# A conditioned two-layer FFN on one core: f made transposed, x loaded by feature range, and the work spread differently over the engines

## The chip, the cores and the metric

The kernel runs on one core of a Trainium2 chip. The metric is the device time of one execution in microseconds (us), lower is better; of several runs the median is given.

## The reference

The input `x` has 64 samples of 32 rows and 512 columns: 2048 rows of 512. Two layers add to it in turn.

```python
# layer 0: cond (per sample: session weights, erf-GELU, time mask), then an int4 FFN with bias
h = gelu(einsum('bct,bch->bht', x * cmask, W_sess[session]) + b_sess[session])
c = (einsum('bht,hs->bst', h, W2) + b2) * tmask
x = x + (c.astype(float16) @ dequantize(qweight, qzeros, scales) + bias)
# layer 1: base linear with a low-rank adapter per sample, then a linear with routed low-rank experts
y = x @ base_weight.T + base_bias + (x @ A[adapter].T) @ B[adapter].T
H = y @ W.T + b
z = y @ A1
weights = soft_top2(softmax(0.5 * H[odd rows, :8] / max|H| + 0.5 * (z @ LiMEs.T)[odd rows] / max|.|))
x = x + H + (z * (repeat(weights, 2) @ LiMEs)) @ Bmat * 0.5
```

## The kernel before

The 2048 rows are 16 tiles (`NT`) of 128 rows; a tile holds four samples (`BT`) of 32 rows. 512 columns are four groups (`KC`) of 128. Semaphores are written by hand on every engine, so each engine's program is a fixed order.

*Prologue.* The layer's two linear maps are folded: G = base_weight.T @ W.T (`G_products`, L1053) and, for all 32 adapters, L = B.T @ W.T (`L`, L1081), which is stored in DRAM and gathered per tile by GpSimd (`gather_L`, L357). Products of float32 data are done as three float32r products of high and low halves; a "hi" copy is ScalarE's, the "lo" subtraction VectorE's. lora_A is loaded in one DMA (L256), transposed by PE (`A_transposes`) and kept in `AT`; lora_B's low halves are `lB_lo` (L651) on VectorE. PE's `constant_z_rows` (L1106) needs `bb_raw`, loaded behind lora_A and x1 in SP's queue.

*Per tile t, over all engines.* PE `hidden(t)` (16 small products), ScalarE `gelu(t)`, PE `cond(t)`, VectorE `make_c(t)` (bias, time mask, out of PSUM) and `c_transpose(t)` (32x32 blocks), PE `ffn_and_x1` (L1159), ScalarE `f_copy`, VectorE `f_bias` and `make_x1` (x + f, rows on partitions). `ffn_and_x1(t, u)` holds four 512-column float16 products of tile t in turn with four 128x128 float32 transposes of tile u's x1. ScalarE `x_hi` and VectorE `x_lo` take the transposed x1 out of PSUM. PE `h_and_z(t)` (L1186) multiplies it with `az`, the adapters' A of this tile's four samples, which SP copies out of `AT` by four DMAs (`fetch_az`, L274); there are three `az` buffers, and `fetch_az(t)` waits until `h_and_z(t - 3)` is done. Then come `h_transpose`, `h_to_z`, and `main(t)` (L1220): twelve products with G and two with the gathered L rows.

*Loop.* PE's tiles 6 to 15 run in `for n in range(S_MAIN, NT)`: in iteration n stand five products of `main`, `h_transpose(n-4)`, `h_to_z(n-5)`, two of `main`, `h_and_z(n-3)`, `cond(n)`, `ffn_and_x1(n-1, n-2)` and `hidden(n+1)`. VectorE adds a finished `main` to x (`add_main`). After the loop come the remaining `main`, the routing (a chain on VectorE and ScalarE, beside PE) and `delta(t)` for the 16 tiles, each added to x on VectorE and stored by SP in the order `FINISH`.

*SP's queue, in order.* ids, W, base_weight, quantised weights, lora_B, x0 (tiles 0, 1), lora_A, x1 (tiles 2, 3), `bb_raw` and small ones; after `z_columns` x2 (tiles 4 to 7), bias, Bmat, x3 (tiles 8 to 11); the stores of L's first half; `az` 0, x4 (tiles 12 to 15), `az` 1 to 15; the output.

Of the kernel before, what the change touches and what calls it, by code (L numbers as in the profile page):

```python
# [13 lines left out]
P = 128  # L14


def adaln_ffn_program(nc, x, sess_ids, seq_lens, lora_ids, chan_counts, W_sess, b_sess, W2, b2,
# [30 lines left out]
    with ExitStack() as ctx:  # L48
# [63 lines left out]


# [63 lines left out]
        names_dma = ["ids", "lora", "w2", "bsess_in", "W0", "W1", "fA", "li", "q", "qz", "sc", "bias", "lA", "Wb0", "Wb1", "Wb2", "Wb3", "bb",  # L177
                     "crow_in", "bz_in", "Bm", "lrow", "x0", "x1", "x2", "x3", "x4"] + [f"lB{m}" for m in range(KC)]
# [8 lines left out]
        s_len = sem("lengths_ready")  # L187
# [25 lines left out]
        s_zmm, s_fin, s_out = sem("delta_psum"), sem("out_ready"), sem("out_stored")  # L213
# [17 lines left out]
        def _(sp):  # L231
# [73 lines left out]
        def _(pool):  # L305
# [72 lines left out]

            def store_L(m):
# [1034 lines left out]
```

## Time and profile before

| | before |
|---|---|
| median of 3 runs | 178.53 us (178.42 to 181.17) |
| profiled execution, device time | 180.09 us |
| its span, first to last instruction | 178.3 us |
| mean granted TensorE clock | 0.988 |

The span is that of the recorded instructions; it lies 0.2 us under the median of the runs. Busy time leaves out the issuing of DMAs, which the timeline of an engine's queue (SPq, ACTq) shows. Matmuls overlap, so a matmul's mean duration is longer than its distance to the next.

### The profile page before, as it was taken

How to read it: one execution, taken by the hardware profiler on the slowest of the kernel's cores; microseconds unless marked ns; L12 is line 12 of the kernel's file. 1: busy time of each engine (PE TensorE's matmuls, PEld its weight loads, DVE VectorE, ACT ScalarE, POOL GpSimd, SP SyncE). 2: the span in 40 equal slices, each digit the busy share in tenths (PEclk: the TensorE clock that was granted, in tenths of full speed). 3: DMA queues.
4: the chain of work that ended last, by engine and by line, in shares of the span. 5: the costliest groups of instructions: out<-in, count | busy, mean ns of one | idle time of the engine just before them, and what ended most of it. 6: DMA issues, size and time to landing. Idle time of an engine off the chain costs nothing.

```text
span 178.3 us, 3920 instructions
## 1 busy us (share of the span) xinstructions
PE 169.6 (95%) x1269; PEld 117.4 (66%) x1269; DVE 134.1 (75%) x318; ACT 70.6 (40%) x165; POOL 69.6 (39%) x96
## 2 busy tenths in 40 slices
PE   6889999999999989699999999999999999999993
PEld 2758564665666756446675666667779868778881
DVE  4999999976598677467997968868564578866941
ACT  0481764463765464233664356535232401023000
POOL 7567823021354627825552851144042822420000
PEclk9999999999999999969999999999999999999999
DMA  3889950399477513975143256234113264562993
GB/s 109 283 280 230 258 179 7 137 286 324 169 239 244 197 47 96 299 215 157 53 170 105 66 180 177 61 78 161 48 36 130 74 207 166 186 209 104 380 342 115
DMA packets 25677, 30.34 MB, mean 170 GB/s; under 512 B 7466, under 2 KB 16810, under 8 KB 25658
## 3 DMA queue, kind: packets, MB, share of 16 engines
q1 hardware_dynamic: 21392, 18.81, 33.4%
q0 software_dynamic: 3648, 11.08, 19.8%
q10 hardware_dynamic: 618, 0.22, 0.5%
q8 instruction: 10, 0.16, 0.4%
q14 instruction: 9, 0.07, 0.1%
HBM read 19.34 MB, written 6.55 MB: 145 GB/s over the span
## 4 chain that ended last, share of the span: by engine, by line
PE 70%; DVE 18%; issue 3%; DMA 3%; ACT 2%; POOL 1%; ACTq 0%; DVEq 0%; POOLq 0%
PE ps_all L1229 24%; PE ps_all L1178 7%; PE ps_all L1090 7%; PE ps_all L1143 5%; PE ps_all L1203 4%; PE ps_all L1233 4%; PE ps_all L1155 4%; PE ps_all L1182 3%; PE ps_all L1201 3%; DMA WT<-L_dram,idx_l 3%; PE ps_all L1369 2%; DVE xT_all L604 2%; DVE f L604 2%; DVE pid_f L623 1%; ACT xT_all L423 1%
## 5 line engine op out<-in xcount | busy, mean ns | idle before, releaser
L1229 PE MATMUL ps_all<-G,xT_all 128*128 128x512 f32 x192 | 52.5, 406 | 0.0
L1229 PEld LDWEIGHTS ps_all<-G,xT_all 128*128 128x128 f32 x192 | 34.1, 189 | 10.8 <-issue 4.8
L341 POOL DMA_INDIRECT wsel<-in_L_cond_W_sess,idx_w x16 | 16.9, 1057 | 46.2 <-PE ps_all L1143 41.6
L604 DVE TENSOR_TENSOR xT_all<-ps_all,xT_all 128x512 fp32r<-128x512 f32 (+2 forms) x37 | 18.9, 510 | 11.5 <-ACT xT_all L423 10.6
L491 ACT ACTIVATE gel<-ps_all,bsess 128x256 f32<-128x256 f32 x64 | 25.2, 484 | 5.9 <-PE ps_all L1143 5.8
L353 POOL DMA_INDIRECT lz<-L_z_dram,idx_l x16 | 15.8, 987 | 23.9 <-PE ps_all L1216 22.4
L1178 PE MATMUL ps_all<-W,cT 128*128 128x512 f16 x64 | 22.1, 393 | 0.0
L423 ACT ACTIVATE xT_all<-ps_all 128x512 fp32r<-128x512 f32 (+1 forms) x36 | 16.3, 456 | 14.3 <-PE ps_all L1216 8.6
L604 DVE TENSOR_TENSOR x_all<-x_all,ps_all 128x512 f32<-128x512 f32 (+1 forms) x24 | 14.8, 662 | 9.1 <-PE ps_all L1369 6.0
L362 POOL DMA_INDIRECT WT<-L_dram,idx_l x16 | 15.8, 987 | 13.8 <-PE ps_all L1233 10.1
L423 ACT ACTIVATE f<-ps_all 128x512 f16<-128x512 f32 x16 | 9.5, 597 | 23.3 <-PE ps_all L1178 23.3
L1182 PE MATMUL ps_all<-ident,x_all 128*128 128x128 f32 x64 | 17.0, 280 | 0.2 <-DVE x_all L604 0.2
L1178 PEld LDWEIGHTS ps_all<-W,cT 128*128 128x128 f16 x64 | 6.2, 100 | 10.8 <-issue 7.4
L611 DVE SCALAR_TENSOR_TENSOR c<-ps_all,b2col,mask 128x512 f16<-128x512 f32 x16 | 11.9, 745 | 0.7 <-PE ps_all L1155 0.6
L1060 PE MATMUL ps_all<-WT,Wbs 128*128 128x512 f32 x48 | 12.1, 401 | 0.3 <-DVE Wbs L604 0.3
L1143 PE MATMUL ps_all<-x_all,wsel 32*64 32x256 f32 x256 | 11.4, 408 | 0.8 <-DVE zsum L604 0.4
L1233 PE MATMUL ps_all<-WT,xT_all 128*128 128x512 f32 x32 | 10.5, 408 | 1.7 <-DMA WT<-L_dram,idx_l 1.7
L1090 PE MATMUL ps_all<-WT,xT_all 128*128 128x512 f32 x48 | 12.0, 398 | 0.0
L604 DVE TENSOR_TENSOR x_all<-x_all,f 128x512 f32<-128x512 f32 x16 | 11.1, 695 | 0.1
L1155 PE MATMUL ps_all<-gel,W2s 64*32 64x256 f32 x256 | 11.0, 403 | 0.0
L423 ACT ACTIVATE hm<-ps_all 128x128 f32<-128x128 f32 x16 | 4.4, 278 | 15.9 <-PE ps_all L1203 13.6
L1060 PEld LDWEIGHTS ps_all<-WT,Wbs 128*128 128x128 f32 x48 | 8.7, 188 | 3.0 <-issue 1.2
(185 smaller groups left out, 267.4 us busy)
## 6 DMA issues: line engine op xcount, KB each, us to landing
out<-x_all SPq DMA_DIRECT2D x15, 256.0 KB, 2.4
x_all<-in_x SPq DMA_DIRECT2D x3, 1024.0 KB, 8.3
az<-AT SPq DMA_DIRECT2D x44, 64.0 KB
Wbs<-AT SPq DMA_DIRECT2D x20, 64.0 KB
x_all<-in_L_ffn_W SPq DMA_DIRECT2D x2, 512.0 KB, 4.4
x_all<-in_L_cond_base_weight SPq DMA_DIRECT2D x4, 256.0 KB, 6.7
x_all<-in_L_cond_lora_B_w SPq DMA_DIRECT2D x4, 256.0 KB, 6.7
x_all<-in_x SPq DMA_DIRECT2D x2, 512.0 KB, 8.0
```

Of the source, the lines that this page charges most:

```text
L341: nc.gpsimd.indirect_dma_start(wsel[:, u, :], None, W_sess.rearrange("s c h -> (s c) h"), bass.IndirectOffsetOnAxis(idx_w[:, t:t + 1], 0)) ...
L423: return nc.scalar.activation(dst, src, ACT.Copy)
L491: nc.scalar.activation(gel[:, j, :], ps[j][:, 0:TH], ACT.Gelu, bias=bsess[:, BT * t + j:BT * t + j + 1]).then_inc(s_gelu, 1)
L604: return nc.vector.tensor_tensor(o, a, bb_, op)
L1060: last = mm(G_bank[k][:, :], Wbs[:, a, j, k * P:(k + 1) * P], WT[:, c, j, :], start=j == 0 and q == 0, stop=j == KC - 1 and q == 2, skip_g ...
L1090: last = mm(ps_7[:, :], lBs[:, a, j, rows], WT[:, c, j, :], start=j == 0 and q == 0, stop=j == KC - 1 and q == 2)
L1143: last = mm(ps[j][HID * q:HID * (q + 1), 0:TH].rearrange("h (m e) -> h m e", e=2), wsel[rows, t % NW, :], x_all[rows, t, :].rearrange("c ( ...
L1155: last = mm(ps[q][C * g:C * (g + 1), TH:D].rearrange("s (j n) -> s j n", j=BT), W2s[half, :], gel[half, :, HID * g:HID * (g + 1)], start=T ...
L1178: last = mm(ps_f[:, :], cT, W16[:, c, :], start=c == 0, stop=c == KC - 1)
L1182: last = nc.tensor.transpose(ps_x[:, c * P:(c + 1) * P], x_all[:, u, c * P:(c + 1) * P], ident[:, :])
L1229: mm(dst, xT_all[:, t, a * KC + j, :], G[:, c, j, :], start=i == 0, stop=False, skip_group_check=True)
L1233: last = mm(dst, xT_all[:, t, NX - 1, :], L_rows[:, t % NW, i - NP, :], start=False, stop=i == NP + 1, skip_group_check=True)
```

## The change

f is written transposed: PE's `ffn(t)` takes the weights as the stationary operand and c as the moving one, 16 products of 128 columns, so x1 is made with features on partitions and PE's transposes of x1 are gone. For that, x is loaded a second time by feature range (`load_by_range`, four DMAs for a tile; tiles 0 to 3 together in four DMAs as "xr") and turned by VectorE's 32x32 transposes (`x_transpose`). The features get another order (32-wide ranges interleaved), which the loads of lora_A, the copies of base_weight and the dequantised weights follow; lora_A is loaded by 16 DMAs, the bias as a column by four and spread by GpSimd. x3 is loaded again later, as its place first holds x by range. Since x is no more there by rows, the identity is added to G by four products and `main` yields x1 + H; ScalarE copies it out (`main_copy`), and four of the last sums are ScalarE's too. ScalarE reads c out of PSUM with its bias (`c_copy`), VectorE only masks it. `lB_lo` goes to GpSimd. The low-rank results (`ps_z`, `ps_hT`, `ps_l48`) lie in banks 4 and 6, no longer beside `hidden`'s, and PE's waits for that sharing are gone.

The diff, cut to its core:

```diff
-        ps_f, ps_x, ps_7 = ps[5], ps[6], ps[7]
+        ps_f, ps_7 = ps[5], ps[7]
         W_bank = ps[0:4]
-        A_bank = [ps_x, ps_7, ps_x, ps_x]
+        A_bank = [ps[6], ps_7, ps[6], ps[6]]
         G_bank = ps[4:8]
         ids_f = ps[4][:, 0:4 * NB].rearrange("p (i n) -> p i n", i=4)
         bs_psum, d2 = ps[0][:, P:P + NB], ps[0][:, P + NB:P + NB + KC * NE]
-        main_bank = [ps[i] for i in (7, 7, 7, 7, 7, 0, 7, 1, 2, 3, 4, 0, 7, 5, 1, 2)]
+        main_bank = [ps[i] for i in (7, 7, 7, 7, 7, 0, 7, 1, 2, 4, 3, 0, 7, 5, 1, 2)]
...
+        z_bank = [ps[4], ps[6]]
 
         def ps_z(t):
-            return ps[2 + t % 2][:, TH:D].rearrange("p (j s r) -> p j s r", s=2, r=RK)
+            return z_bank[t % 2][:, 0:TH].rearrange("p (j s r) -> p j s r", s=2, r=RK)
 
         def ps_hT(t):
-            return ps[2 + t % 2][:, TH:TH + P]
+            return z_bank[t % 2][:, TH:TH + P]
 
         def ps_l48(t):
-            return ps[2 + (t + 1) % 2][:, TH + P:TH + P + ZW]
+            return z_bank[(t + 1) % 2][:, TH + P:TH + P + ZW]
...
+        BY_ACT = [8, 10, 12, 13]
+        by_dve = [t for t in FINISH if t not in BY_ACT]
+        finished = {t: (s_finA, BY_ACT.index(t) + 1) if t in BY_ACT else (s_fin, by_dve.index(t) + 1) for t in range(NT)}
...
-            sp.dma_start(lA_raw, lora_A.rearrange("a r d -> (a r) d").rearrange("(m p) d -> p m d", p=P)).then_inc(dma["lA"], 16)
+            for m in range(KC):
+                for g in range(P // C):
+                    sp.dma_start(lA_raw[:, m, :].rearrange("p (k g i) -> p g k i", g=P // C, i=C)[:, g],
+                                 lora_A.rearrange("a r d -> (a r) d")[m * P:(m + 1) * P, g * P:(g + 1) * P].rearrange(
+                                     "p (k i) -> p k i", i=C)).then_inc(dma["lA"], 16)
...
+            for k in range(KC):
+                sp.dma_start(bias_col[:, k:k + 1],
+                             bias16_in.rearrange("(g k i a) -> k g i a", g=P // C, i=C, a=1)[k]).then_inc(dma["bias"], 16)
...
+            for g in range(P // C):
+                sp.dma_start(x_all[C * g:C * (g + 1), 8:12, :].rearrange("c t (j n) -> c (t j) n", n=P),
+                             x[0:4 * BT, :, P * g:P * (g + 1)].rearrange("b c n -> c b n")).then_inc(dma["xr"], 16)
             load_x("x2", 4, 8)
             sp.wait_ge(s_deq, 1)
-            sp.dma_start(bias16[:, :], row(bias16_in).to_broadcast([P, D])).then_inc(dma["bias"], 16)
             sp.dma_start(bm_raw, Bmat.unsqueeze(0).to_broadcast([BT, R32, D])).then_inc(dma["Bm"], 16)
-            load_x("x3", 8, 12)
...
+            def load_by_range(t):
+
+                sp.wait_ge(s_lo, t - 3)
+                for g in range(P // C):
+                    sp.dma_start(x_by_range(t)[C * g:C * (g + 1), :].rearrange("c (j n) -> c j n", n=P),
+                                 x[BT * t:BT * (t + 1), :, P * g:P * (g + 1)].rearrange("j c n -> c j n")).then_inc(s_xr[t % 4], 16)
...
+            load_by_range(4)
+            load_by_range(5)
+            sp.wait_ge(s_xtr, 4)
+            load_x("x3", 8, 12)
             for t in range(NAZ, NT):
                 fetch_az(t)
+                if t + 3 < NT:
+                    load_by_range(t + 3)
...
+            def lB_lo(m):
+                rows = slice(m * P, (m + 1) * P)
+                pool.wait_ge(s_lBhi, m + 1)
+                nc.gpsimd.tensor_tensor(lBs[:, 1, :, rows].rearrange("p j (a r) -> p j a r", r=RK),
+                                        lB_raw[m].rearrange("p a j r -> p j a r"),
+                                        lBs[:, 0, :, rows].rearrange("p j (a r) -> p j a r", r=RK).bitcast(F32),
+                                        ALU.subtract).then_inc(s_lBlo, 1)
+
+            for m in range(KC):
+                lB_lo(m)
+            pool.wait_ge(s_deq, 1)
+            pool.wait_ge(dma["bias"], 16 * KC)
+            nc.gpsimd.tensor_copy(bias16[:, :].rearrange("p (k c) -> p k c", k=KC),
+                                  bias_col[:, :].unsqueeze(2).to_broadcast([P, KC, P])).then_inc(s_bias, 1)
 
...
+            def c_copy(t):
+                act.wait_ge(s_cond, t + 1)
+                if t == 0:
+                    act.wait_ge(dma["w2"], 16 * 3)
+                else:
+                    act.wait_ge(s_cT, t)
+                nc.scalar.activation(c16[:, 0, :].rearrange("p (q n) -> p q n", q=2), ps_c, ACT.Identity, bias=b2col[:, :]).then_inc(s_cc, 1)
+
+            def main_copy(t):
+                act.wait_ge(s_main, t + 1)
+                copy(x_all[:, t, :], main_bank[t][:, :]).then_inc(s_evac, 1)
...
+            def x_transpose(t):
+                if t < 4:
+                    dve.wait_ge(dma["xr"], 16 * (P // C))
+                else:
+                    dve.wait_ge(s_xr[t % 4], 16 * (P // C) * (t // 4))
+                nc.vector.transpose(x_all[:, t, :].rearrange("p (k j c) -> p j k c", k=KC, j=BT),
+                                    x_by_range(t).rearrange("p (j k c) -> p j k c", k=KC, j=BT)).then_inc(s_xtr, 1)
 
             def make_x1(t):
                 dve.wait_ge(s_b16, t + 1)
-                dve.wait_ge(dma[in_group(t)], 16)
+                dve.wait_ge(s_xtr, t + 1)
...
+            def make_c(t):
+                dve.wait_ge(s_cc, t + 1)
+                dve.wait_ge(s_mask, t + 1)
+                tt(c16[:, 0, :], c16[:, 0, :], mask16[:, :], ALU.mult).then_inc(s_c16, 1)
...
+                if j == KC - 1:
+                    pe.wait_ge(s_const, 3)
                 for k in range(KC):
                     if j == 0 and k == 2:
                         pe.wait_ge(s_fA, 1)
                     for q, (a, c) in enumerate(pairs):
                         last = mm(G_bank[k][:, :], Wbs[:, a, j, k * P:(k + 1) * P], WT[:, c, j, :],
-                                  start=j == 0 and q == 0, stop=j == KC - 1 and q == 2, skip_group_check=True)
+                                  start=j == 0 and q == 0, stop=False, skip_group_check=True)
                     if j == KC - 1:
+                        last = mm(G_bank[k].rearrange("p (g k i) -> p k g i", g=P // C, i=C)[:, k], ident16,
+                                  ident16.rearrange("p (g i) -> p g i", i=C), start=False, stop=True, skip_group_check=True)
                         last.then_inc(s_Gp, 1)
 
             def z_columns():
...
-                    pe.wait_ge(s_c16, t)
-                if t == 5:
-                    pe.wait_ge(s_zsum, 1)
-                if t >= 6:
-                    pe.wait_ge(s_hTlo, t - 4)
-                    pe.wait_ge(s_zsum, t - 3)
-                    pe.wait_ge(s_zc, t - 5)
+                    pe.wait_ge(s_cc, t)
...
+            def ffn(t):
+
+                pe.wait_ge(s_cT, t + 1)
+                if t == 0:
+                    pe.wait_ge(s_deq, 1)
+                    pe.wait_ge(s_Gz, 2)
+                    pe.wait_ge(s_Lz, 1)
+                else:
+                    pe.wait_ge(s_f16, t)
+                for k in range(KC):
+                    for c in range(KC):
                         cT = cT16[:, t % 2, :].rearrange("p (q m e) -> p q e m", q=2, e=2)[:, c // 2, c % 2]
-                        last = mm(ps_f[:, :], cT, W16[:, c, :], start=c == 0, stop=c == KC - 1)
-                        if c == KC - 1:
...
+                        last = mm(ps_f[:, k * P:(k + 1) * P], W16[:, c, k * P:(k + 1) * P], cT, start=c == 0, stop=c == KC - 1)
+                last.then_inc(s_ffn, 1)
...
-                pe.wait_ge(s_gelu, min(BT * max(t + 3, min(t + 4, 5)) + 1 + t % 2, BT * NT))
...
-            pe.wait_ge(s_c16, NT)
-            main(5, 0, 7)
-            pe.wait_ge(s_cz, 1)
-            main(10, 0, 4)
-            ffn_and_x1(NT - 1, NT - 2)
+            pe.wait_ge(s_cc, NT)
+            main(5, 0, 5)
+            ffn(NT - 1)
             h_transpose(NT - 4)
             h_to_z(NT - 5)
             h_and_z(NT - 3)
-            main(5, 7, 7)
-            main(10, 4, 4)
-            ffn_and_x1(None, NT - 1)
+            main(5, 5, 9)
+            main(10, 0, 5)
             h_transpose(NT - 3)
             h_to_z(NT - 4)
             h_and_z(NT - 2)
+            main(10, 5, 3)
             pe.wait_ge(s_evac, 5)
             main(6, 0, 7)
```

## Rows read from the trace of the kernel before

**Rows 1.** The page's busy time of each engine, share of the span and instructions.

```profile
PE 169.6 (95%) x1269; PEld 117.4 (66%) x1269; DVE 134.1 (75%) x318; ACT 70.6 (40%) x165; POOL 69.6 (39%) x96
```

**Rows 2.** The chain that ended last, its share of the span by engine.

```profile
PE 70%; DVE 18%; issue 3%; DMA 3%; ACT 2%; POOL 1%; ACTq 0%; DVEq 0%; POOLq 0%
```

**Rows 3.** PE's timeline in a steady tile: start us, us, engine line op, count.

```profile
100.70 0.39 PE L1178 MATMUL ps_all<-W,cT 128*128 128x512 f16 x1
100.92 0.27 PE L1182 MATMUL ps_all<-ident,x_all 128*128 128x128 f32 x1
...
101.68 0.38 PE L1178 MATMUL ps_all<-W,cT 128*128 128x512 f16 x1
...
102.19 0.72 PE L1143 MATMUL ps_all<-x_all,wsel 32*64 32x256 f32 x16
...
105.40 0.56 PE L1201 MATMUL ps_all<-az,xT_all 128*128 128x128 f32 x4
...
108.06 0.71 PE L1143 MATMUL ps_all<-x_all,wsel 32*64 32x256 f32 x16
```

**Rows 4.** SP's queue, timeline from 48 to 100 us: start us, us, count.

```profile
48.94 0.60 SPq L233 DMA_DIRECT2D x_all<-in_x  x1
...
61.04 8.79 SPq L279 DMA_DIRECT2D az<-AT  x8
...
90.65 8.81 SPq L279 DMA_DIRECT2D az<-AT  x8
```

**Rows 5.** Lines 278, 279, 299: durations ns min/median/max, first and last start us.

```profile
L278 SPq TENSOR_LOAD <-lora_i x64: 262/266/855, 43.4 to 127.5; - x64
...
L279 SPq DMA_DIRECT2D az<-AT x44: 493/494/1056, 44.7 to 128.2; - x44
...
L299 SPq DMA_DIRECT2D out<-x_all x16: 332/332/482, 162.9 to 175.8; - x16
```

**Rows 6.** Waits of SP's queue: us in total, times, longest us.

```profile
SPq L278 <- PE ps_all L1203: 5.3, 5, 1.2
```

**Rows 7.** Loads ahead of 26 us: line 244, issue, landing, PE's wait, packets 15:18, 2:9.

```profile
L244 SPq DMA_DIRECT2D x_all<-in_L_cond_lora_B_w x4: 470/1490/2564, 6.8 to 14.6; - x4
...
DMA to landing us min/median/max: 5.5/6.7/9.0
...
17.19 0.91 SPq L256 DMA_DIRECT2D x_all<-in_L_cond_lora_A_w  x1
...
x_all<-in_L_cond_lora_A_w SPq DMA_DIRECT2D x1, 1024.0 KB, 7.0
...
PEld ps_all L1110 <- DMA bb_raw<-in_L_cond_base_bias: 0.4, 1, 0.4
...
L1110 PEld LDWEIGHTS ps_all<-Rz,bb_raw x8: 79/84/84, 26.1 to 26.4; 128*1 128x1 f32 x8
...
q1 hardware_dynamic: 1581, 0.47, 81.4%
...
q10 hardware_dynamic: 338, 0.09, 6.0%
```

**Rows 8.** Groups of instructions by line and shape: busy us, mean ns, idle before.

```profile
L795 DVE STREAM_TRANSPOSE cT<-c 128x256 int32<-128x256 int32 x16 | 7.1, 441 | 0.3
...
L1178 PEld LDWEIGHTS ps_all<-W,cT 128*128 128x128 f16 x64 | 6.2, 100 | 10.8 <-issue 7.4
...
L330 POOL IOTA iota<- 128x512 f16 x1 | 3.0, 3038 | 0.2 <-POOL m L317 0.2
```

**Rows 9.** PE's timeline at `h_and_z(3)` and `h_and_z(15)`.

```profile
66.61 0.52 PE L1203 MATMUL ps_all<-az,xT_all 128*128 128x256 f32 x3
...
137.21 0.61 PE L1203 MATMUL ps_all<-az,xT_all 128*128 128x256 f32 x3
```

**Rows 10.** PE's stall at 72 us; then a stretch's busy times, granted clock, DMA share.

```profile
73.78 0.73 PE L1233 MATMUL ps_all<-WT,xT_all 128*128 128x512 f32 x2 [1.69 <-DMA WT<-L_dram,idx_l]
...
75.50:78.90 3.40, 3.40 (x25) 1.51 (x24) 2.48 (x7) 0.28 (x1) 1.23 (x2) 0.55 0.75 203
```

More of the change, by code:

```diff
@@ L111, in xT_part, with x_by_range @@
             return xT_flat[:, tile * NX * P + at:tile * NX * P + at + n]
+        ident16 = cT16[:, 1, 0:P]
+        def x_by_range(tile):
+            return x_all[:, (8 if tile < 4 else -4) + tile, :]
         W_raw = x_all[:, 0:4, :]
@@ L186, in adaln_ffn_program @@
         s_pool, s_chain = sem("pool_chain"), sem("dve_chain")
-        s_len = sem("lengths_ready")
+        s_len, s_bias, s_cc = sem("lengths_ready"), sem("bias_spread"), sem("c_biased")
+        s_xtr = sem("x_transposed")
+        s_xr = [sem(f"x_range_in{u}") for u in range(4)]
         s_Wtr, s_WThi, s_WTlo = sem("W_psum"), sem("WT_hi"), sem("WT_lo")
@@ L844, in _ @@
             unpack(3).then_inc(s_deq, 1)
-            for m in range(KC):
-                lB_lo(m)
             A_lo(0)
@@ L869, in _ @@
             time_mask(4)
+            c_transpose(3)
+            x_transpose(2)
             f_bias(2)
@@ L888, in _ @@
             constant_row()
-            f_bias(4)
+            c_transpose(5)
+            time_mask(6)
+            x_transpose(4)
             hT_lo(1)
             add_z(0)
+            x_lo(3)
             sum_hz(2)
             mask_h(2)
-            x_lo(3)
-            c_transpose(5)
-            make_x1(4)
-            time_mask(6)
             for n in range(S_MAIN, NT + 5):
-                if n > S_MAIN and (n - S_MAIN) % 2 == 1 and (n - S_MAIN) // 2 < NI:
-                    add_main((n - S_MAIN) // 2)
+                if n - 2 < NT:
+                    f_bias(n - 2)
+                    make_x1(n - 2)
+                if n - 1 < NT:
+                    x_transpose(n - 1)
                 if n - 4 < NT:
@@ L951, in _ @@
             signal(ts_(small[:, 0:2], small[:, 10:12], oddp[:, 0:1], None, ALU.mult))
-            add_main(5)
             dve.wait_ge(s_rp, 1)
@@ L977, in _ @@
             signal(tt(v(4), v(2), bc(col(7)), ALU.subtract))
-            add_main(6)
             dve.wait_ge(s_ra, 2)
@@ L1000, in _ @@
                 tt(zp[:, tiles, 1:2, :].bitcast(F32R), z4, zp[:, tiles, 0:1, :], ALU.subtract).then_inc(s_zs, 1)
-            for t in FINISH:
-                dve.wait_ge(s_zmm, finished[t])
+            for t in by_dve:
+                dve.wait_ge(s_zmm, FINISH.index(t) + 1)
+                if t < 7:
+                    dve.wait_ge(s_evac, t + 1)
+                    tt(x_all[:, t, :], x_all[:, t, :], delta_bank[t][:, :], ALU.add).then_inc(s_fin, 1)
+                    continue
                 for cols in (slice(0, TH), slice(TH, D)) if t == FINISH[-1] else (slice(0, D),):
-                    tt(x_all[:, t, cols], x_all[:, t, cols], delta_bank[t][:, cols], ALU.add).then_inc(s_fin, 1)
+                    nc.vector.tensor_copy(x_all[:, t, cols], delta_bank[t][:, cols]).then_inc(s_fin, 1)
         @block.tensor
@@ L1254, in _ @@
             L(0)
-            ffn_and_x1(0)
+            ffn(0)
             constant_z()
@@ L1260, in _ @@
             cond(2)
-            ffn_and_x1(1)
-            ffn_and_x1(None, 0)
+            ffn(1)
             hidden(3)
@@ L1265, in _ @@
             cond(3)
-            ffn_and_x1(2, 1)
+            ffn(2)
             hidden(4)
@@ L1270, in _ @@
             cond(4)
-            ffn_and_x1(3, 2)
+            ffn(3)
             hidden(5)
@@ L1276, in _ @@
             cond(5)
-            ffn_and_x1(4, 3)
+            ffn(4)
             h_transpose(1)
@@ L1295, in _ @@
                 cond(n)
-                ffn_and_x1(n - 1, n - 2)
+                ffn(n - 1)
                 if n + 1 < NT:
                     hidden(n + 1)
-            pe.wait_ge(s_c16, NT)
-            main(5, 0, 7)
-            pe.wait_ge(s_cz, 1)
-            main(10, 0, 4)
-            ffn_and_x1(NT - 1, NT - 2)
+            pe.wait_ge(s_cc, NT)
+            main(5, 0, 5)
+            ffn(NT - 1)
             h_transpose(NT - 4)
```

133 lines of the change are left out of this document (58 added, 75 removed).

## The prediction, made ahead of the run

> **What bounds the kernel now.** I first read the engines' busy time [rows 1], to see which engine has no room: TensorE is busy for 95% of the span, VectorE for 75%, ScalarE and GpSimd for 40%. The chain that ended last [rows 2] says the same: 70% of it is PE, 18% VectorE. So what counts is PE's program, which is in a fixed order, and every moment at which it could be made to wait. I therefore read PE's timeline for one steady tile [rows 3]. From one `hidden` (102.19) to the next (108.06) are 5.87 us, with no gap.
>
> Then I looked for queues that are nearly as full as PE, which the busy table doesn't show, because issuing a DMA isn't counted as busy. SP's queue is such a one [rows 4]. From 44.7 us to 128.7 us [rows 5] it does little but fetch `az`, four DMAs for a tile: from tile 3 (61.04) to tile 9 (90.65) are 29.6 us, so 4.93 us for a tile, of PE's 5.87. Each fetch first loads an adapter number from SBUF (0.27 us), does some register work, and issues for 0.49 us [rows 5]; they start 1.18 us apart ((8.79 - 0.49)/7 in the run of eight). Over those 84 us SP waited for PE for only 5.3 us [rows 6]. Hence SP has 5.3 us of slack in this stage, and no more.
>
> The third thing to see is the loads ahead of 26 us [rows 7]: PE reaches `constant_z_rows` and waits 0.4 us for `bb_raw`, up to 26.1 us; that load stands in SP's queue behind lora_A and x1. Nothing here has slack either.
>
> **What the change takes off PE.** The 64 transposes of x1 go. A pair (one 512-column f16 product, one transpose) repeats every 0.327 us ((101.68 - 100.70)/3) and the transpose starts 0.22 us after the product [rows 3], so a transpose costs 0.11 us and `ffn_and_x1` 1.31 us. The new `ffn` has 16 products of 128 columns with 16 weight loads. No such row exists. Below: the columns alone, 16 x 0.22/4 = 0.87 us. Above: four L1201 products, 128 columns with a float32 weight load, take 0.56 us from the first start to the last end [rows 3], so 16 x 0.14 = 2.24 us. The float16 weight load of L1178 takes 100 ns from its start to its end [rows 8], of which the next load need not wait for all; I go near the lower end, 0.93 us. The gain is 0.38 us a tile, 6.1 us for 16 tiles (from -14.9 to 7.0).
>
> The Trainium skill ("TensorE: Matmul & The Clock Gate", Back-to-back issue gap) gives about 81 ns per matmul for a stream of loads and products with N = 128. By it the new `ffn` would be 1.30 us and the gain nil. That would not move the forecast, where SP sets the tile, but it would put 6.1 us on rivals 2 and 3 below. No run here shows such a stream yet.
>
> The identity in G adds four 128-column products ahead of `constant_z_rows`, at most 0.4 us; the wait for `bb_raw` below covers them, and the cost would be 0.25 us without it. The steady tile shows no wait that the bank changes could remove.
>
> **What it adds to the other engines.** VectorE had 134.1 us in all, of 178.3 [rows 1]. It gets 16 transposes of 128x512 float32. The row for 128x256 is 0.44 us [rows 8]; I take 0.8, bounds 0.44 and 1.6, so 13 us (7 to 26). It loses `lB_lo`, seven `add_main`, four last additions and part of c, which is at least those fifteen operations. ScalarE has 70.6 us and gets 27 copies of c, main and deltas. Neither comes near a tile of 7 us (below), so I cost them at nothing; without that cover VectorE could show, by up to 26 - 15 x 0.44 = 19 us at the worst price. `lB_lo` on GpSimd: at most the 3.0 us of the 512-element iota each [rows 8], at least nothing beside other work, so up to 12 us while PE stands in D, below: nothing on the path. Without D it could hold L(0) for a few us. The last additions become copies of the same size: nothing.
>
> **Step D: lora_A in small pieces, at 17 to 35 us.** The load of 512 runs of 2 KB becomes 16 DMAs with 8192 runs of 128 B, still ahead of x1 and `bb_raw` in the same queue. What a run costs: the 256-byte ones of lora_B took 24.7 ns each (81.4% of 16 engines x 3 us, over 1581 packets); the small ones of ScalarE's queue took 20 ns (6.0% of 16 engines x 7 us, over 338) [rows 7]. The last lora_B DMA lands at 14.6 + 5.5 = 20.1. Then 512 packets for each engine: 10.2 us at 20 ns, 12.6 at 24.7. Of 128 B I know no row, so I take the 20 ns of the small ones. x1 and `bb_raw` follow 1.9 us behind lora_A as now (17.19 + 7.0 = 24.2, and 26.1). So `bb_raw` lands at 32.2 us (34.6 high). At the low end the runs cost nothing and the issue binds: 17.19 + 16 x 0.54 = 25.8, 1.1 for x1 and `bb_raw`, and 1.5 to land (step S): 28.4. PE, in order, stands from 26.1 us. After a stall its clock is low: the wait of 1.69 us at 72 us was followed by 3.4 us at a granted clock of 0.55 (1.2 GHz for most of them) [rows 10], which loses 3.4 x 0.45 = 1.5 us. D = 6.1 + 1.5 = 7.6 us; low 2.3 + 1.5 = 3.8, high 8.5 + 1.5 = 10.0. PE is dense behind it (95% busy over the span), so it gets nothing of this back, and SP's `az` stream, which starts once the last part of A (`s_Alo`) is split and L's second part stored, shifts with it.
>
> **Step S: SP's queue becomes the bound, 45 to 150 us.** In it stand 12 x 4 = 48 more DMAs (`load_by_range` 4 to 15) and the re-load x3. Each has the bytes and the run length of an `az` DMA (64 KB, 128 runs of 512 B), but a fixed address: I take 0.49 + 0.05 us. Low 0.33 + 0.05 (the median store of `out` [rows 5]), high 0.60 + 0.05 (the static load x4 in [rows 4]). 48 x 0.54 = 25.9 us (18.2; 31.2). A tile then costs SP 4.93 + 2.16 = 7.1 us (6.5 to 7.5) against 5.87 - 0.38 = 5.5 on PE; even with `ffn` at its upper price PE has 6.8, and S changes by nothing. The stream's last issue ends at 128.7 - 5.3 (waits that vanish, as SP is now behind) + 0.5 (x3) + 25.9 = 149.8, and lands 1.5 us later (tile 3: last issue ends at 61.04 + 3 x 1.18 + 0.49 = 65.1, PE uses it at 66.6 [rows 9]): 151.3 (143.6; 156.6). Before, `h_and_z(15)` started at 137.2 [rows 9]. So that is S = +14.1 us (low +6.4, high +19.4). The PE gain of 6.1 us and the 1.7 us wait for L's first rows [rows 10] drown in it: PE waits at each `h_and_z` instead. What follows `h_and_z(15)` is 178.3 - 137.2 = 41.1 us and as before.
>
> **The sum.** 178.3 (span of the profiled execution) + 7.6 + 14.1 = 200.0. The median of the runs is 178.53, 0.2 above that span, so I say 200 us. With both low ends 178.3 + 3.8 + 6.4 = 188.5; with both high 207.7.
>
> The Trainium skill ("DMA: Bandwidth & Descriptors", Issuing engines are not separate DMA queues) says the time to initiate a DMA on a sequencer is usually small relative to the DMA itself. By that rule S would not come, and the time would be that of rival 2 or 3. For this queue the trace disagrees: 0.49 us of issue and 1.18 us from start to start for transfers of 64 KB [rows 5].
>
> **Rivals.** (1) *Only S*: the small runs hide in other work. For it: no 128-byte row is known. Against: the issue alone keeps `bb_raw` to 28.4. 178.3 + 14.1 = 192.4 us. Chance 0.14. (2) *Only D*: range loads issue almost free, PE stays the bound. For it: a store issues in 0.33 us. Against: 48 of those already exceed 5.3 us. 178.3 + 7.6 - 6.1 = 179.8 us. Chance 0.08. (3) *Faster*, PE's gain shows: it decides if lora_A costs no more than the 4.1 us it takes now (20.1 to 24.2), i.e. 8 ns a run, and 48 issues fit into SP's 5.3 us, 0.11 us each. 178.3 - 6.1 = 172.2 us. Chance 0.09. (4) *The clock stays low* in the SP-bound stage: each tile now has 7.1 - 5.5 = 1.6 us of PE idle, about the wait at 72 us. One low stretch costs 1.5 us, 5.5 + 1.5 = 7.0, still under 7.1; if all of it ran at 0.55 (5.5/0.55 = 10) ten tiles would add 29 us: 229 us. Against: a low clock makes PE busier, which takes its own cause away. Chance 0.07. My forecast has 0.62.
>
> The range that leaves out rivals 2 to 4 and little more is 188 to 208. About 2% is what a measurement here can tell from no change. Faster: 0.09 (rival 3). Within 2%: 0.08 (rival 2). Slower: 0.62 + 0.14 + 0.07 = 0.83.
>
> **What would show it.** PE's wait for `bb_raw` in `constant_z_rows`, some 6 us, with the granted clock low behind it: step D. SP's issues without a wait for `h_and_z` from tile 3 on, about 7 us from one tile's `az` to the next, and PE's largest waits those of `h_and_z` for the DMA of `az`, 1.6 us each: step S. Ffn at about 0.9 us a tile: the gain on PE. It is wrong if SP waits for PE in the steady tiles, or if PE's tile stays dense at 5.5 us.

## The result, and the profile after

| | before, same chip | changed | ratio, 95% interval |
|---|---|---|---|
| median of the runs, us | 179.6 (178.4 to 181.2) | 202.4 (201.6 to 204.7) | 1.128 [1.123, 1.133] |
| span of the profiled execution, us | 178.3 | 202.9 | |

200.0 us were forecast, 188 to 208. Slower by 13%. The ratio goes by the quicker executions of each kernel and the medians by all, and the profiled execution of the changed kernel took 204.7 us, 2.3 us more than the median.

The page after, the lines that answer to [rows 1] and [rows 2]: busy time, and the chain by engine.

```profile
PE 173.8 (86%) x1401; PEld 123.3 (61%) x1401; DVE 134.2 (66%) x320; ACT 89.0 (44%) x192; POOL 77.0 (38%) x101
...
PE 56%; SPq 17%; DVE 11%; issue 7%; DMA 5%; ACT 2%; DVEq 0%
```

PE's share fell from 95% to 86%, VectorE has its old 134 us, and SP's queue (SPq), which did not occur in the chain before, holds 17% of it. The reader should look for the two places where PE now stands. The first is in PE's timeline at 26 us:

```profile
25.99 0.71 PE L1218 MATMUL ps_all<-x_all,wsel 32*64 32x256 f32 x16
31.34 1.01 PE L1191 MATMUL ps_all<-Rz,bb_raw 128*1 128x64 f32 x8 [4.64 <-DMA bb_raw<-in_L_cond_base_bias]
```

Behind it, busy times from 31 to 37 us (PE, PEld, DVE, ACT, POOL, then granted clock, DMA share, GB/s; the first number is the length):

```profile
31.00:37.00 6.00, 5.66 (x20) 2.20 (x22) 2.41 (x6) 0.00 (x0) 2.33 (x3) 0.50 0.07 8
```

`constant_z_rows` starts at 31.34 in place of 26.1 us [rows 7], because lora_A's 16 pieces (first row below) stand ahead of `bb_raw` in SP's queue. Behind the wait the granted clock is 0.50, that is 1.2 GHz. The second place is the steady stage, in SP's queue, which answers to [rows 4]:

```profile
16.86 10.52 SPq L269 DMA_DIRECT2D x_all<-in_L_cond_lora_A_w  x16
...
52.20 4.19 SPq L305 DMA_DIRECT2D az<-AT  x4
...
74.11 4.06 SPq L305 DMA_DIRECT2D az<-AT  x4
...
104.12 4.05 SPq L305 DMA_DIRECT2D az<-AT  x4
108.22 2.06 SPq L297 DMA_DIRECT2D x_all<-in_x  x4
110.98 4.05 SPq L305 DMA_DIRECT2D Wbs<-AT  x4
115.08 2.01 SPq L297 DMA_DIRECT2D x_all<-in_x  x4
117.79 4.36 SPq L305 DMA_DIRECT2D az<-AT  x4
...
146.82 4.05 SPq L305 DMA_DIRECT2D az<-AT  x4
151.58 4.06 SPq L305 DMA_DIRECT2D Wbs<-AT  x4
156.35 4.03 SPq L305 DMA_DIRECT2D az<-AT  x4
```

L305 is the `az` DMA (`Wbs` is one of its three buffers), L297 the load by range. From 104.12 to 110.98 and to 117.79 are 6.8 us a tile: 4.05 for `az`, 2.0 for the ranges, the rest the reading of the next adapter number. Some tiles take longer, up to 8.1 us. The ten that carry a range load, from tile 3 (74.11) to tile 13 (146.82), take 7.27 us each, and the last two, which carry none, 4.77. In this stage SP waits for PE no more; in [rows 6] it did for 5.3 us. PE waits instead, in `h_and_z` (L1267), eleven times, 18.2 us in all. Its waits:

```profile
PE ps_all L1267 <- issue: 12.9, 8, 3.5
PE ps_all L1267 <- DVE xT_all L680: 5.3, 3, 2.2
PE ps_all L1191 <- DMA bb_raw<-in_L_cond_base_bias: 4.6, 1, 4.6
```

In the first line the profile names no releaser, and in the second it names `x_lo`, which was done well before (for the wait that ended at 111.81, at 105.4 us). What is left is `az`. Each such wait ends 1.4 to 4.3 us after the last `az` DMA of its tile was issued.

### The profile page after: what moved, and what is told of

Its sections match the earlier page's. It is cut to its first block, busy times and chain, and to the rows that moved or that the text cites. A ratio compares the mean times of both kernels' runs of the same rounds, so it can differ in the third digit from the quotient of the medians.

```text
span 202.9 us, 4244 instructions
## 1 busy us (share of the span) xinstructions
PE 173.8 (86%) x1401; PEld 123.3 (61%) x1401; DVE 134.2 (66%) x320; ACT 89.0 (44%) x192; POOL 77.0 (38%) x101
## 3 DMA queue, kind: packets, MB, share of 16 engines
q0 software_dynamic: 3648, 11.08, 18.2%
## 4 chain that ended last, share of the span: by engine, by line
PE 56%; SPq 17%; DVE 11%; issue 7%; DMA 5%; ACT 2%; DVEq 0%
PE ps_all L1292 20%; PE ps_all L1267 5%; PE ps_all L1246 5%; SPq L269 5%; PE ps_all L1230 4%; SPq L305 4%; PE ps_all L1296 4%; SPq L304 3%; PE ps_all L1151 3%; PE ps_all L1265 3%; PE ps_all L1171 3%; DVE xT_all L680 3%; SPq L255 3%; PE ps_all L1218 2%; DMA x_all<-in_L_ffn_W 2%
## 5 line engine op out<-in xcount | busy, mean ns | idle before, releaser
L1267 PE MATMUL ps_all<-az,xT_all 128*128 128x256 f32 x44 | 11.2, 338 | 12.0 <-issue 6.7
L1246 PEld LDWEIGHTS ps_all<-cT,W 128*128 128x128 f16 x256 | 16.6, 103 | 7.4 <-issue 7.4
L1246 PE MATMUL ps_all<-cT,W 128*128 128x128 f16 x256 | 19.6, 234 | 0.0
L1267 PEld LDWEIGHTS ps_all<-az,xT_all 128*128 128x128 f32 x44 | 7.5, 207 | 15.3 <-issue 8.6
L680 DVE TENSOR_TENSOR xT_all<-ps_all,xT_all 64x128 fp32r<-64x128 f32 (+2 forms) x21 | 7.9, 376 | 9.9 <-ACT xT_all L470 9.6
L548 ACT ACTIVATE c<-ps_all,b2col 128x512 f16<-128x512 f32 x16 | 11.0, 687 | 6.4 <-PE ps_all L1230 6.3
L470 ACT ACTIVATE xT_all<-x_all 128x512 fp32r<-128x512 f32 x20 | 12.4, 634 | 3.1 <-DMA x_all<-in_L_cond_lora_B_w 2.5
L834 DVE STREAM_TRANSPOSE x_all<-x_all 128x512 f32<-128x512 f32 x16 | 11.1, 697 | 2.6 <-DMA x_all<-in_x 2.6
L680 DVE TENSOR_TENSOR c<-c,mask 128x512 f16<-128x512 f16 x16 | 7.7, 483 | 7.0 <-ACT c L548 6.8
L1171 PE MATMUL ps_all<-WT,xT_all 128*128 128x512 f32 x48 | 12.1, 400 | 0.0
```

Of the source, the lines that this page charges most:

```text
L470: return nc.scalar.activation(dst, src, ACT.Copy)
L680: return nc.vector.tensor_tensor(o, a, bb_, op)
L1171: last = mm(ps_7[:, :], lBs[:, a, j, rows], WT[:, c, j, :], start=j == 0 and q == 0, stop=j == KC - 1 and q == 2)
L1246: last = mm(ps_f[:, k * P:(k + 1) * P], W16[:, c, k * P:(k + 1) * P], cT, start=c == 0, stop=c == KC - 1)
L1267: last = mm(ps_z(t), xT_all[:, t, k, :], az_buf[t % NAZ][:, :, k, :, :], start=k == 0, stop=k == KC - 1, skip_group_check=True)
```

## The experiments

All times are medians, with the range of the executions where it is wide; "before" in each group of runs that shared a chip was between 178.3 and 179.4 us.

**One step alone, on the kernel before.** First step S: 48 DMAs of 64 KB with nothing that depends on them.

```diff
+ def load_spare(t):
+     for g in range(4):
+         sp.dma_start(spare[t - 4, g], x[BT*t:BT*(t+1), :, P*g:P*(g+1)]...)
+ load_spare(4); load_spare(5)
  for t in range(NAZ, NT):
      fetch_az(t)
+     if t + 3 < NT: load_spare(t + 3)
```

> The kernel before with 48 more DMAs in SP's queue, at the places of the range loads, each 64 KB in 128 runs of 512 B from x to a spare DRAM tensor that nobody reads. Nothing else is changed. Theory S: the last az issue ends at 128.7 - 5.3 + 48 x 0.54 = 149.3 instead of 128.7, so h_and_z(15) starts at about 151 instead of 137.2, and the time is 191 to 194 us. Rival (the issues hide in SP's slack or beside PE): 180 us or less.

Measured: 200.3 us, 1.120 [1.113, 1.127]. SP's queue in its timeline (L281 `az`, L297 the additions):

```profile
66.21 4.32 SPq L281 DMA_DIRECT2D az<-AT  x4
70.57 2.53 SPq L297 DMA_DIRECT2D spare<-in_x  x4
73.81 4.12 SPq L281 DMA_DIRECT2D az<-AT  x4
77.97 2.53 SPq L297 DMA_DIRECT2D spare<-in_x  x4
81.21 4.12 SPq L281 DMA_DIRECT2D Wbs<-AT  x4
```

The durations of L297, ns min/median/max:

```profile
L297 SPq DMA_DIRECT2D spare<-in_x x48: 597/600/646, 60.3 to 140.3; - x48
```

Not one byte of these DMAs is used, PE's program is that of before, and the kernel loses 21 us. SP's queue is full, and PE waits for `az`. By itself this run can't tell the place in the queue from the traffic of 3 MB more; the run with the ranges issued by GpSimd, below, does. The loss is more than the 12 to 15 us expected: issuing a DMA from DRAM to DRAM took 600 ns against 432 ns (median) for the range loads of the changed kernel, so a tile took 7.5 us here (66.21 to 141.62, ten tiles) and 7.3 there.

Then step D: lora_A in the change's 16 DMAs, transposed on PE by 64 products with 32 stationary columns in place of 16 transposes, so that A comes out in the old order.

```diff
- sp.dma_start(lA_raw, lora_A...)
+ for m in range(KC):
+     for g in range(P // C):
+         sp.dma_start(lA_raw[:, m, :].rearrange("p (k g i) -> p g k i", ...)[:, g], lora_A...)
  # A_transposes(k), for each m:
- last = nc.tensor.transpose(A_bank[k][:, m*P:(m+1)*P], lA_raw[:, m, k*P:(k+1)*P], ident)
+ for g in range(P // C):
+     last = mm(A_bank[k][C*g:C*(g+1), m*P:(m+1)*P], lA_raw[:, m, <32 columns>], ident)
```

> The kernel before with lora_A loaded by the 16 DMAs of 128-byte runs; PE puts the ranges back in order (64 products of 32 stationary columns in place of 16 transposes, some 0.6 us more). Nothing else is changed. Theory D: bb_raw lands at 31 to 32 us instead of 26.0, PE waits some 5 us and then runs at a low clock for 3 us, and the time is 186 to 188 us. Rival (the shift is won back in the later stages): 182 us or less.

Measured: 187.8 us (184.6 to 188.9), without an interval. That is 8.5 over before by the median, and 5.2 by the quickest of the four executions. PE waits for `bb_raw` as forecast:

```profile
PE ps_all L1117 <- DMA bb_raw<-in_L_cond_base_bias: 5.2, 1, 5.2
```

**One step taken out of the changed kernel.** D out, by one load of lora_A and the 64 small products:

> The changed kernel with lora_A loaded by one DMA of 2 KB runs, as before; PE puts the 32-wide ranges in order instead (64 products of 32 stationary columns with the identity in place of 16 transposes, some 0.6 us more). Theory D (the 128-byte pieces hold up bb_raw, and all behind it shifts): PE's wait for bb_raw goes back to about 0.4 us, the az stream starts at about 45 us where it was 52.2, and 7 to 8 us are gained: about 195 us. Rival (SP's queue in the later stage swallows whatever is gained early, as it is the bound there): no change, 202 us, with the az stream no earlier than now.

Measured: 200.1 us, 1.114 [1.108, 1.120], only 2.3 us under the changed kernel. The wait for `bb_raw` was gone, but TensorE stood at the same instruction for `G`, up to 29.81 us. VectorE's timeline, and GpSimd's beside it, show why:

```profile
22.53 1.51 DVE L679 TENSOR_SCALAR zall<-wide 128x512 int32<-128x512 int32 x1
24.07 1.66 DVE L676 TENSOR_TENSOR f<-zall,bias 128x512 f16<-128x512 int32 x1
25.77 1.41 DVE L676 TENSOR_TENSOR W<-f,c 128x512 f16<-128x512 f16 x1
27.21 1.40 DVE L676 TENSOR_TENSOR c<-c,mask 128x512 f16<-128x512 f16 x1
28.64 0.42 DVE L676 TENSOR_TENSOR mask<-iota,len 128x512 f16<-128x512 f16 x1
...
22.29 6.04 POOL L410 TENSOR_TENSOR xT_all<-x_all,xT_all 128x512 fp32r<-128x512 f32 x4
```

Operations like the first four took 0.43, 0.69, 0.42 and 0.42 us elsewhere in this timeline. Beside `lB_lo` (L410) each lasts about as long as one of GpSimd's four subtractions, 1.5 us, and 4.0 us are lost. Two runs test that. `lB_lo` alone moved, on the kernel before:

> The kernel before with one edit of the change: lB_lo's four subtractions run on GpSimd, behind rowsum, and not on VectorE. Theory (they get in each other's way): VectorE's operations from 22.4 to 28.4 us take 1.4 to 1.7 us each, about 4 us in all, G's halves begin at 29 in place of 25.2 us, TensorE waits about 3 us in constant_z_rows, then its clock is low for a while: 181.5 to 183.5 us. Rival (they run side by side): VectorE is 2.5 us less busy, and the time is 178 to 179.5 us.

Measured: 181.2 us, 1.010 [1.007, 1.014]. VectorE is stretched there too:

```profile
22.45 1.51 DVE L618 TENSOR_SCALAR zall<-wide 128x512 int32<-128x512 int32 x1
24.00 1.66 DVE L615 TENSOR_TENSOR f<-zall,bias 128x512 f16<-128x512 int32 x1
25.69 1.41 DVE L615 TENSOR_TENSOR W<-f,c 128x512 f16<-128x512 f16 x1
27.14 0.75 DVE L622 SCALAR_TENSOR_TENSOR c<-ps_all,b2col,mask 128x512 f16<-128x512 f32 x1
```

The contention is shown, its price is less than I said: 1.8 us. `make_c`, which reads PSUM, is not stretched (0.75 us, as ever). PE waited 0.95 us for it and 0.49 us for `G`, not the 3 us expected, as it came later than in the kernel before: in this execution its granted clock had been 0.75 from 12 to 18 us. The other run puts `lB_lo` back on VectorE in the changed kernel with one load of lora_A:

> The changed kernel with lora_A in one DMA (as in the run with one load), and with lB_lo back on VectorE, behind the last unpack as before; SP's first range load stands ahead of the wait for lB_lo. In the run with one load four operations of VectorE took 1.40 to 1.66 us while GpSimd ran lB_lo (0.42 to 0.69 us before), 4.0 us more in all, so that G's halves began at 28.98 us and TensorE waited 1.5 us for them; the az stream began at 49.95 us and the time was 200.1 us. Theory (VectorE and GpSimd get in each other's way): these four are back at 0.42 to 0.69 us, the wait for G is gone, the az stream begins at 46.6 to 48 us (44.7 before the change, and 1.9 us for the small products), and as SP sets the pace behind it, the time is 197 to 198.5 us. Rival (it is the 64 small products and SP alone that cost): VectorE's operations are long here too, or the az stream still begins at 50 us: 200 us.

Measured: 198.8 us (195.6 to 199.2), without an interval. All four operations are back at 0.41 to 0.69 us, `G_lo` starts at 24.95 us, `constant_z_rows` at 26.81, `az` at 46.92, all as the theory said. The `az` stream begins 3.0 us earlier than in the run before (49.95) and ends 1.6 us earlier (153.0 against 154.6), as SP's queue took 106.0 us for it and not 104.7. The time fell by 1.3 us in the median, by 3.0 from quickest to quickest. So in the changed kernel D and this contention lie on top of each other: without the wait for `bb_raw`, TensorE waits 1.5 us for `G`.

S out: the ranges of tiles 6 to 15 are issued by GpSimd, two tiles at a time, so half the DMAs, and those in another queue.

> The changed kernel with the range loads of tiles 6 to 15 taken out of SP's queue: GpSimd issues them, four DMAs for a pair of tiles. The same bytes in the same 512-byte runs, half as many DMAs. Theory S (SP's time to issue is the bound): az for a tile comes every 5.5 us instead of 7.3, PE's waits at h_and_z nearly vanish, and 12 to 16 us are gained: 186 to 190 us. Rival 1 (it is the traffic of the second load of x on the DMA engines): no more than 3 us gained, 199 us or more. Rival 2 (the longer chain over ScalarE and VectorE holds PE): waits of PE at h_and_z or hidden for VectorE or ScalarE remain, and 5 us or less are gained.

Measured: 193.5 us, 1.071 [1.065, 1.077], 9 us less than the changed kernel with every byte of the traffic still there, so it is the issues in SP's queue and not the traffic that cost most of S. How much of that is the other queue and how much the halved number was not separated. SP waits for PE again, and undisturbed tiles of PE are 5.34 us long, where before they took 5.87 [rows 3]:

```profile
105.27 0.71 PE L1225 MATMUL ps_all<-x_all,wsel 32*64 32x256 f32 x16
110.61 0.71 PE L1225 MATMUL ps_all<-x_all,wsel 32*64 32x256 f32 x16
115.95 0.71 PE L1225 MATMUL ps_all<-x_all,wsel 32*64 32x256 f32 x16
```

It misses the expected 186 to 190 by two waits that the move left or made. Eight range loads and x3 still stood ahead of az(3), and the gathers of `lz` stood behind the range loads in GpSimd's queue. PE's waits:

```profile
PE ps_all L1274 <- issue: 6.8, 2, 4.4
PE ps_all L1286 <- DMA lz<-L_z_dram,idx_l: 4.2, 2, 3.0
PE ps_all L1198 <- DMA bb_raw<-in_L_cond_base_bias: 2.7, 1, 2.7
```

The third line bears on step D, which this kernel has unchanged. In PE's timeline and the busy times from 31 to 37 us:

```profile
31.03 0.61 PE L1198 MATMUL ps_all<-Rz,bb_raw 128*1 128x64 f32 x8 [2.73 <-DMA bb_raw<-in_L_cond_base_bias]
...
31.00:37.00 6.00, 5.97 (x50) 2.75 (x51) 2.94 (x7) 1.72 (x4) 2.81 (x4) 1.00 0.15 34
```

`bb_raw` comes as late as in the changed kernel's profile. But PE, whose granted clock had been 0.72 from 12 to 18 us, came 1.6 us later and waited less, and the clock did not fall behind the wait (1.00 where it was 0.50). az(0) started at 49.04 us in place of 52.20. So the same step D delayed `az` by 4.3 us in one execution and 7.5 in another.

**Towards a repaired kernel.** From here on one load of lora_A, `lB_lo` on VectorE, and all ranges of tiles 4 to 15 issued by GpSimd in pairs, behind its gathers.

```diff
+ def load_pair(t, gs):
+     pool.wait_ge(s_lo, t - 2)
+     for g in gs:
+         pool.dma_start(x_all[C*g:C*(g+1), t-4:t-2, :]..., x[BT*t:BT*(t+2), :, P*g:P*(g+1)]...)
  # sync:
- load_by_range(4); load_by_range(5); load_by_range(t + 3)
- load_x("x3", 8, 12)          # behind az(2)
+ load_x("x3", 8, 12)          # behind az(5)
```

> As the run with lB_lo back on VectorE, and the range loads of tiles 4 to 15 are issued by GpSimd, two tiles at a time (24 DMAs in place of 48), behind its gathers and split over two steps, so that the gathers are not held up; x3 follows az(5) in SP's queue. Theory (SP's queue is what the change costs): SP waits for TensorE again in the steady tiles, a tile takes 5.35 us on TensorE in place of 5.87, no wait of h_and_z for az is over 1 us. From the kernel before: 178.3 + 1.9 (small products) - 16 x 0.28 (ffn) = 175.7, and 1.7 less if the wait for L's first rows is gone: 174 to 178 us, faster than before. Rival (other waits take its place: VectorE's and ScalarE's order, GpSimd's gathers late as in the run with pairs from GpSimd, 4.2 us there): 180 to 186 us, with those waits in PE's rows.

Measured: 187.9 us (185.2 to 190.2); the theory's 174 to 178 failed. The steady tiles were dense, but I had moved x3 too far back: its 1 MB was issued at 78.8 us and `hidden(8)`, due at 82, stood until it was in. PE's waits:

```profile
PE ps_all L1227 <- DMA x_all<-in_x: 6.2, 1, 6.2
PE ps_all L1276 <- DMA az<-AT: 2.2, 1, 2.2
```

> As the run with all repaired, but x3 stands behind az(2) and x4 behind az(5) in SP's queue, in place of x4 behind az(0) and x3 behind az(5). In that run TensorE waited once for x3, 6.2 us at 82 us, ran at the low clock behind it, and waited 2.2 us for az(1), which was issued just behind x4's 1 MB; its median was 187.9 us, its profile's span 184.9. Theory (SP's queue and what I put into it are all that is left): both waits are gone, h_and_z(15) starts at 144.1 - 6.2 - 1.5 (clock) - 1.5 = 135 us (137.2 before the change), and 40.8 us follow: 176 us, range 174 to 179, so a little faster than before. Rival (TensorE's gain is given back, because the order of the other engines is made for a longer tile): new waits of TensorE for VectorE, ScalarE or GpSimd's gathers in the steady tiles, tiles not at 5.35 us: 180 to 184 us.

Measured: 187.1 us, 1.047 [1.044, 1.051]: this rival was nearer. The range loads of tiles 4 and 5, issued from 62.05 us beside x3 (62.08), were in at 71.4; in the run before, without x3 beside them, they were issued from 63.85 and in at 68.9. So VectorE stood in `x_transpose` and TensorE behind it, for `hm`. The waits of VectorE, and of PE:

```profile
DVE x_all L837 <- DMA x_all<-in_x: 13.8, 4, 7.5
...
PE ps_all L1281 <- DVE hm L676: 5.4, 2, 4.4
PE ps_all L1275 <- issue: 2.5, 1, 2.5
```

In this kernel PE is nearer to being the bound, so it is a place to price D once more, by the change's own 16 pieces and 16 transposes:

> As the run with x3 behind az(2), but with lora_A in the change's 16 DMAs of 128-byte runs and the change's 16 transposes. So it is the changed kernel without its 48 DMAs in SP's queue and without lB_lo on GpSimd: step D alone, with TensorE as the bound. Theory (D as predicted, 7.6 us, less the 1.9 us that the 64 small products cost the other run): TensorE waits 4 to 6 us for bb_raw, its clock is low behind that, az(0) is issued at 50 to 52 us, and the time is 5 to 6 us over that of the run with one load: 181 to 184 us. Rival (the stall is made good again further down, where SP has slack or where TensorE would wait anyway, for L's first rows and for az(1)): within 2 us of the run with one load.

Measured: 191.7 us, 1.075 [1.071, 1.079], 4.6 us over its sister (187.1), a little under what was expected. The sister pays for the small products: A_transposes 0 and 1 are 1.95 us long in its timeline against 1.09, and each of the other two 1.08 against 0.66, so 1.7 us in all (I had said 1.9). That makes D 6.3 us by the medians. By the two profiled executions (spans of 187.2 and 185.0) it is 3.9: TensorE waited 2.5 us for `bb_raw`, and the granted clock behind it was 0.72. Some of D may be hidden there by the waits that both kernels have.

The next kernel reads the ranges of tiles 4 to 7 by four 256 KB DMAs as soon as A is transposed, into lora_A's place, and x4 behind az(7):

> As the run with x3 behind az(2), whose median was 187.1 us and whose span 185.0. There VectorE waited 7.5 us at 64 us and 4.0 us at 81.5 us in x_transpose for the range loads of tiles 4 and 6, and behind it TensorE 4.4 and 1.0 us for hm, and 2.5 us for az(2). Here the ranges of tiles 4 to 7 are read by four 256 KB DMAs, issued by GpSimd as soon as A is transposed, into the place of lora_A (x4, which stood there, follows behind az(7)); the rest is as it was. Theory (what is left of the loss is the range loads that land late, wherever they are issued): VectorE no longer waits in x_transpose, TensorE not for hm, h_and_z(15) starts 4.4 + 1.0 + 1.5 (low clock) us and more earlier, at 135 to 138 us, and the time is 176 to 180 us, about that of the kernel before. Rival (the 1 MB more that are read through the same 16 DMA engines delay az and the gathers wherever they are put): the waits turn up again at az, lz or x3, and the time stays over 183 us.

Measured: 181.3 us (178.1 to 184.5), 1.005 [1.000, 1.010]. Both sides had a part: `x_transpose` no longer held TensorE up, and 5.8 us came back, but a gather of `lz`, issued by 87.9 us beside x4's 1 MB (89.2), was waited for until 92.85. PE's waits:

```profile
PE ps_all L1291 <- DMA lz<-L_z_dram,idx_l: 2.9, 1, 2.9
PE ps_all L1279 <- issue: 2.6, 1, 2.6
```

The last edit is one of order: the second store of L issued by GpSimd, `gather_lz` first in each of its steps, x4 in two halves.

> As the run with the ranges of tiles 4 to 7 read early (181.3 us), and three things moved: the store of L's second part is issued by GpSimd, so that az(0) does not stand behind it in SP's queue; GpSimd issues the gather of lz first in each step, ahead of gather_w and mask_w; and x4's 1 MB is read in two halves, behind az(7) and az(9). There TensorE waited 2.6 us for az(2), 2.9 us for lz(4) (its gather landed 5 us after its issue, beside x4 and range loads) and 1.2 us for L's first rows. Theory (these waits are a matter of order in the two queues): az(0) is issued 1.5 to 3 us earlier, the waits for az(2) and lz are gone or under 1 us, tiles stay at 5.35 us, and the time is 174 to 178 us, faster than the kernel before by up to 2%. Rival (they are the price of more traffic, and come back elsewhere): 180 to 182 us.

Measured: 176.9 us, 0.987 [0.982, 0.992]. The interval lies below 1, so it is faster than the kernel before, but by less than the 2% that the prediction asked for. The page's busy line:

```profile
PE 165.2 (94%) x1513; PEld 119.8 (68%) x1513; DVE 132.2 (75%) x324; ACT 88.9 (50%) x192; POOL 86.2 (49%) x118
```

A tile in PE's timeline, which answers to [rows 3]; from `h_and_z` (L1283) to the next are 5.34 us, and `ffn` (L1262) takes 1.02:

```profile
111.65 0.52 PE L1283 MATMUL ps_all<-az,xT_all 128*128 128x256 f32 x3
...
113.26 1.09 PE L1262 MATMUL ps_all<-cT,W 128*128 128x128 f16 x16
114.28 0.71 PE L1234 MATMUL ps_all<-x_all,wsel 32*64 32x256 f32 x16
...
116.99 0.52 PE L1283 MATMUL ps_all<-Wbs,xT_all 128*128 128x256 f32 x3
```

The two moves of it that fit the kernel before (the store and the order of the gathers) are worth nothing by themselves:

> The kernel before, with the two moves of the last run that it can take: the store of L's second part by GpSimd, and the gather of lz first in each step. The last run was 0.987 of the kernel before. Theory (that gain is TensorE's: ffn and the transposes, 0.5 us a tile, less the small products): these two moves alone change nothing that can be measured, 178 to 179.5 us, since TensorE stays dense with its tile of 5.87 us. Rival (the moves give it, and the change gives nothing even when repaired): 176.5 to 177.5 us, the wait of 1.7 us for L's first rows gone.

Measured: 179.1 us, 0.999 [0.995, 1.003]; the wait for L's first rows stayed (1.6 us). So the gain is not theirs; it goes with TensorE's shorter tile, once the change's transfers are out of the way.

## Why the prediction was right, and where its numbers were not

- **What bounds the kernel.** Right. PE was the bound, and SP's queue the next: 48 DMAs that nobody waits for cost the kernel before 21 us.
- **Step D**, 7.6 us. `bb_raw` was issued at 27.97 us, and `constant_z_rows` ran at 31.34 where 32.2 was said. From `constant_z_rows` (26.1) to the start of `A_transposes` (30.21) were 4.1 us before, and 6.9 after (31.34 to 38.23), with a granted clock of 0.50 up to 37 us. So the stall was 5.2 us, not 6.1, and the low clock cost 2.8, not 1.5: behind a wait of 4.6 us the low stretch was longer than the one behind 1.69 us in [rows 10]. The two errors cancel: az(0) started at 52.20, 7.5 us later than at 44.70. That this is so near to 7.6 is luck, as the size changes from one execution to the next: az(0) was 4.3 us late in the run with the ranges from GpSimd, where the clock did not fall. Less the small products, D alone was 6.8 us by the median of its four executions and 3.5 by the quickest, and 6.3 or 3.9 us in the repaired kernel.
- **Step S**, 14.1 us. `az` from its first to its last issue took 84.0 us before and was put at 105.1 (84.0 - 5.3 + 0.5 + 25.9); it took 108.2 (52.20 to 160.4). The step that was mis-sized is the price of 0.54 us for a range load: the 48 took 27.7 us with their gaps, 0.58 each, most of them 0.51 and some far more (432 ns median, 1708 at most). The rest is chiefly az(1), 5.97 us of issues where it had been 4.05. `h_and_z(15)` started at 162.16, 1.8 us behind the last issue where 1.5 was said; forecast 158.9. But it did not wait there: TensorE's last wait for `az` ended at 152.33, in `h_and_z(13)`, and from there on its own work ran without one. So the queue set the pace up to tile 13, and that the sum with the landing of az(15) comes so near is in part luck. What followed `h_and_z(15)` was 40.7 us (41.1). These terms make up 202.9 - 200.0 in the profiled execution; between the medians the change cost 22.8 us, where 21.7 were forecast.
- **The gain on PE**, 0.38 us a tile. `ffn` takes 1.03 us where 0.93 was said (105.74 to 106.77), 64 ns for a product of 128 columns. But `ffn_and_x1` had taken 1.41 (106.65 to `hidden` at 108.06), not 1.31, so 0.38 became 0.38. By the figure of about 81 ns in the Trainium skill ("TensorE: Matmul & The Clock Gate", Back-to-back issue gap) the gain would have been an estimated 0.11 us (1.41 - 1.30); here the stream is faster, 64 ns. That the gain drowns in SP's queue was right; freed, it made tiles of 5.34 us. The other 0.15 us of 5.87 - 5.34, about 0.1 of it around `h_transpose`, I had put at nothing; whether the new bank gives it, no run tells.
- **Costs put at nothing.** VectorE's and ScalarE's new work was hidden. `lB_lo` on GpSimd was called nothing on the path, "a few us" for L(0) without D. It was 1.5 us each, under the 3.0 of the bound, but the mechanism was another: it stretches VectorE's operations. In the changed kernel it hides under the wait for `bb_raw`; alone it costs 1.8 us.
- **Rivals.** Only S (192.4), only D (179.8), and the faster case were out: D's wait and S's queue are both in the rows. The clock in the SP-bound stage did drop in places (0.85 in the mean from 60 to 100 us, 0.93 from 100 to 140), but SP waited for PE in none of these tiles, so the low clock did not set their length.
- **The rule on issuing engines.** The prediction set it aside for this queue, and the runs bear that out: 0.43 to 0.60 us of issue for 64 KB, and 22 us between 198.8 and 176.9 us for a kernel with and without those issues in SP's queue (and the order of its other loads mended). The rule stands in the Trainium skill ("DMA: Bandwidth & Descriptors", Issuing engines are not separate DMA queues).

Not settled: what share of the waits in `h_and_z` is landing time stretched by other traffic (1.4 to 4.3 us from issue to use), since the trace doesn't name the DMA that they waited for.

## What to carry to other kernels

Before work is moved from a full engine to DMAs, count what their queue does already: its issues are not in the busy table, and here SP had 5.3 us of slack for 26 us of new issues. The gain on the full engine is real and can be had, but only when each new transfer has a queue with room and a due time that it meets: it took six kernels, each with an edit or more to the last, to turn 1.128 into 0.987. An early load whose runs become short delays everything behind it in its queue, so look for the smallest and most urgent load there, not only for the load itself.

## What the runs showed of the hardware

- Four of VectorE's operations that read SBUF only (int32 and float16, 128x512), of 0.42 to 0.69 us, took 1.40 to 1.66 us each while GpSimd ran `tensor_tensor` of 1.5 us; one that also reads PSUM kept its 0.75 us. The Trainium skill ("SBUF — State Buffer", SBUF: two separate sides) calls this an exclusive lock on a shared pair of ports, held for a whole instruction; the rows agree.
- Issuing a DMA on SP took 432 ns (median) for DRAM to SBUF with 512-byte runs, 494 for `az` at a register's address, 600 for DRAM to DRAM, each 64 KB.
- Sixteen float16 products with 128 columns and a weight load each took 1.03 us from the first to what follows, 64 ns each.
- The same late `bb_raw` cost more or less by the granted clock behind the wait: from the wait's end to `A_transposes` were 4.1 us at 1.00 (a wait of 2.73 us), 5.8 at 0.72 (2.54) and 6.9 at 0.50 (4.64).
